# A routed expert layer whose chunks run expert by expert in turns, with one chunk per partition in its order tables, and the last four weight splits behind the table doublings

**Profile.** The page is one execution under the profiler, slowest core; times in us unless marked ns, Lnnn a source line. Parts: engine busy times, 40 slices in busy tenths (PEclk is TensorE's granted clock), DMA queues, the critical chain, the costliest instruction groups (busy, mean ns, idle before and its releaser), DMA issues.

```text
span 816.8 us, 11653 instructions
## 1 busy us (share of the span) xinstructions
PE 753.5 (92%) x3905; PEld 616.6 (75%) x3905; DVE 663.2 (81%) x1572; ACT 540.6 (66%) x926; POOL 141.9 (17%) x138
## 2 busy tenths in 40 slices
PE   9791376999999998989999999999999999999998
PEld 8540365888888646868888888888888887999997
DVE  4689967899937689999899899978777778877775
ACT  3763122344434368878899899889999997665663
POOL 0077771000000254643044000000000000000000
PEclk9996588899999999999999999999999999999999
DMA  9775622689976512413032112112221210000000
GB/s 309 292 259 184 205 88 82 194 269 284 280 220 192 165 39 66 90 31 103 23 102 80 41 39 62 45 44 47 54 46 46 52 26 0 15 14 20 14 21 26
DMA packets 81273, 85.15 MB, mean 104 GB/s; under 512 B 7360, under 2 KB 59840, under 8 KB 80960
## 3 DMA queue, kind: packets, MB, share of 16 engines
q1 hardware_dynamic: 76672, 75.87, 31.0%
q0 software_dynamic: 4096, 8.40, 3.6%
q10 hardware_dynamic: 448, 0.17, 0.1%
HBM read 59.12 MB, written 25.30 MB: 103 GB/s over the span
## 4 chain that ended last, share of the span: by engine, by line
PE 79%; DVE 16%; issue 2%; DMA 1%; ACT 1%; SPq 0%; DVEq 0%
PE ps L1846 20%; PE ps L1847 19%; PE ps L1848 19%; PE ps L1969 6%; PE ps L2045 3%; PE ps L2192 3%; DVE hid_lo L1772 2%; PE ps L1862 2%; PE ps L2219 1%; PE ps L1948 1%; PE ps L1939 1%; PE ps L1868 1%; DMA wraw<-w 1%; DVE xn L1447 1%; DVE wc L1167 1%
## 5 line engine op out<-in xcount | busy, mean ns | idle before, releaser
L1772 DVE TENSOR_TENSOR hid_lo<-hid,hid_hi 128x512 fp32r<-128x512 f32 x256 | 175.8, 688 | 44.6 <-ACT hid_hi L887 41.8
L886 ACT ACTIVATE hid<-ps,b_sb 128x512 f32<-128x512 f32 x256 | 176.7, 690 | 44.7 <-PE ps L1848 25.0
L887 ACT ACTIVATE hid_hi<-ps,b_sb 128x512 fp32r<-128x512 f32 x256 | 174.6, 682 | 0.0
L1846 PE MATMUL ps<-hid_hi,w_lo 128*128 128x512 f32 x256 | 101.4, 396 | 4.4 <-DVE hid_lo L1772 4.2
L1846 PE MATMUL ps<-xt_hi,w_lo 128*128 128x512 f32 x256 | 102.7, 401 | 1.4 <-DVE xn L1439 1.4
L1848 PE MATMUL ps<-hid_hi,w_hi 128*128 128x512 f32 x256 | 100.2, 391 | 0.0
L1848 PE MATMUL ps<-xt_hi,w_hi 128*128 128x512 f32 x256 | 100.1, 391 | 0.0
L1847 PE MATMUL ps<-xt_lo,w_hi 128*128 128x512 f32 x256 | 100.0, 391 | 0.0
L1847 PE MATMUL ps<-hid_lo,w_hi 128*128 128x512 f32 x256 | 99.9, 390 | 0.0
L798 ACT ACTIVATE act<-ps 128x512 f32<-128x512 f32 (+1 forms) x57 | 34.0, 597 | 82.6 <-PE ps L1848 82.6
L664 POOL DMA_INDIRECT u_both<-y_slots,slot x56 | 64.9, 1160 | 86.1 <-DVE hid_lo L1772 70.6
(11 more groups left out here) (342 smaller groups left out, 1532.0 us busy)
## 6 DMA issues: line engine op xcount, KB each, us to landing
gate_row<-gates_dram SPq DMA_DIRECT2D x64, 256.0 KB, 4.7
wc<-w_split SPq DMA_DIRECT2D x57, 256.0 KB, 3.6
w_split<-wc SPq DMA_DIRECT2D x8, 768.0 KB, 3.6
x_slots<-prod SPq DMA_DIRECT2D x11, 512.0 KB, 7.2
xc<-x_slots SPq DMA_DIRECT2D x19, 256.0 KB, 4.3
y_slots<-yo SPq DMA_DIRECT2D x19, 256.0 KB, 4.2
wst<-w SPq DMA_DIRECT2D x16, 256.0 KB, 4.4
wd<-w SPq DMA_DIRECT2D x19, 192.0 KB, 2.8
```

Of the source, the lines that this page charges most:

```text
L886: nc.scalar.activation(hid1[:, u % 4], ps[:, u % 4], ACT.Gelu_apprx_tanh, bias=b1_sb[:, u:u + 1])
L887: nc.scalar.activation(hid1_hi[:, u % 4], ps[:, u % 4], ACT.Gelu_apprx_tanh, bias=b1_sb[:, u:u + 1]).then_inc(hid1_done, 1)
L1772: tt(hid1_lo[:, u % 4], hid1[:, u % 4], hid1_hi[:, u % 4].bitcast(F32), sub).then_inc(hid1_lo_done, 1)
L1846: mm(dst, a_lo, b_hi, start=first, stop=False)
```

**Timings so far.**

| | us |
|---|---|
| median of 3 runs | 818.45 |
| the runs | 813.31 to 822.16 |
| profiled execution, time | 818.68 |
| profiled execution, span of the trace | 816.8 |
| granted clock, mean | 0.968 |

**Computes.**

```python
xn = _layernorm(x)
# _L0_attn_ref
A = -exp(log_A_real) + 1j * A_imag; dtA = exp(log_dt)[:, None] * A
Ct = (C_re + 1j * C_im) * (exp(dtA) - 1.0) / A
K = 2.0 * real(einsum('hn,hnl->hl', Ct, exp(dtA[:, :, None] * l)))
y = irfft(rfft(xn, n=2 * L) * rfft(K, n=2 * L))[:, :L]
attn = _layernorm(xn + y + xn * D) * ln_w + ln_b
# _L0_ffn_ref, 8 experts, hidden size 341
top_v, top_i = top_k(einsum('bsd,ed->bse', xn, Wg), 2)
gating = softmax(where(mask, gate_logits, -inf))
hidden = silu(einsum('bsd,ehd->bseh', xn, W1)) * einsum('bsd,ehd->bseh', xn, W2)
ffn = einsum('bsed,bse->bsd', einsum('bseh,edh->bsed', hidden, W3), gating)
x = x + attn + ffn
```

**Change tried.**

1. **Order of chunks.** The chunks are taken in turns: the first of every expert, then the second of every expert, and so on. Three tables of 23 numbers say it: chunk_at (which chunk is q-th), expert_at, blocks_at (how many blocks it needs). DVE computes them with one chunk per partition (chunk_order), PE turns them into one row (three products of 1×23), DVE copies them (chunk_tables). SP reads chunk_at for each x_load and y_store, and blocks_at too for the early loads.
2. **Order on DVE and ACT.** All moments, expm1 and the phases come ahead of scale0; tanh and exp of the states ahead of root0. discretise takes the place of expm1_start behind the top-2 search. angles comes ahead of the wait for weights 2 and 3. w0_low(4) to (7), gates0 and chunk_order come behind the doublings, and ACT's w0_high(6), (7) between k_copy(1) and k_copy(2).
3. **Start of the chunks.** Nothing is loaded for a chunk until all w0_split stores have landed and the tables are there; then rows 0, weights 0, rows 1, weights 1. PE's turn_inputs(0) stands between the khat products, whose banks are 4, 5, 7, 1. Chunk 0 runs like the others; input_low(1, 1) comes ahead of khat_parts and the products.
4. **Products.** EARLY is 6: 12 products in chunk 0 and none ahead of it, so all others are one chunk later.

```diff
-PER_CHUNK, EARLY = 6, 12
+PER_CHUNK, EARLY = 6, 6
...
+                if e == 3:
+                    for i, row in enumerate((skip, ln_w)):
...
             def x_load(q, s):
-                sp.dma_start(xc[:, s], x_slots[bass.ds(q * W, W)].rearrange("(p t) r -> p t r", t=4)).then_inc(xc_in[s], 16)
+                sp.dma_start(xc[:, s], x_slots[bass.ds(chunk(q) * W, W)].rearrange("(p t) r -> p t r", t=4)).then_inc(xc_in[s], 16)
+
+            def x_load_early(q, s):
+                rows = chunk(q) * W
+                sp.wait_ge(blocks_done, sp.value_load(blocks_at[0:1, q:q + 1], min_val=1, max_val=BLOCKS))
+                sp.dma_start(xc[:, s], x_slots[bass.ds(rows, W)].rearrange("(p t) r -> p t r", t=4)).then_inc(xc_in[s], 16)
 
             for s in range(2):
                 sp.wait_ge(w0_stored[s], 16 * E // 2)
-            sp.wait_ge(slots_done, 3)
+            sp.wait_ge(slots_done, 5)
+            sp.wait_ge(blanks_out, 16 * -(-NC // 2))
             for q in range(2):
+                x_load_early(q, q)
                 e = expert(q)
                 for j in range(J0):
                     up_load(e, q, j)
                 down_load(e, q)
-            sp.wait_ge(blanks_out, 16 * -(-NC // 2))
-            sp.wait_ge(blocks_known, 1)
-            sp.wait_ge(blocks_done, sp.value_load(first_blocks[0:1, 0:1], min_val=1, max_val=BLOCKS))
-            x_load(0, 0)
-            sp.wait_ge(blocks_done, BLOCKS)
-            x_load(1, 1)
             sp.wait_ge(khat_mm, M)
             sp.wait_ge(xct_done, 1)
-            x_load(2, 0)
+            x_load_early(2, 0)
...
             for g in range(G):
                 xt_copy(g)
-                if g == 4:
-                    root0(0)
+            act_e.wait_ge(decay_done, 1)
+            nc.scalar.activation(ks[:, 5], ks[:, 4], ACT.Tanh, scale=0.5).then_inc(trig_done, 1)
+            nc.scalar.activation(ks[:, 6], ks[:, 4], ACT.Exp).then_inc(trig_done, 1)
+            root0(0)
             root0(1)
...
+            act_e.wait_ge(w0_lo_done, E)
+            khat_copy(0)
+            khat_copy(1)
+            input_high(0, 0)
+            khat_copy(2)
+            khat_copy(3)
...
-            s_th = expm1_rest()
             w0_low(0)
             w0_low(1)
-            phases(s_th)
+            angles()
             dve.wait_ge(ws_hi_done, 2)
...
-            discretise()
+            discretise_rest()
             w0_low(2)
             w0_low(3)
-            discretise_rest()
-            angles()
-            gates0()
+            base_powers()
+            doublings(0)
+            doublings(1)
             w0_low(4)
             w0_low(5)
-            base_powers()
-            doublings(0)
-            w0_low(6)
-            w0_low(7)
-            doublings(1)
+            chunk_order()
...
-            spectrum_sums()
+            chunk_tables()
+            gates0()
+            spectrum_sums(0)
+            w0_low(6)
+            w0_low(7)
+            spectrum_sums(1)
...
+            pe.wait_ge(order_done, 1)
+            pe.wait_ge(k_copied, 2 * KC - 2)
+            for i in range(3):
+                last = mm(ps[0:1, 6, i * NC:(i + 1) * NC], of_chunk[:, i:i + 1], order_f[:], start=True, stop=True)
+            last.then_inc(order_turned, 1)
```

More of the change, by code:

```diff
@@ L762, in _ @@
             nc.scalar.activation(base[:, 3], base[:, 3], ACT.Exp).then_inc(base_done, 1)
-            for e in range(4, 6):
+            act_e.wait_ge(top2_done, 1)
+            nc.scalar.activation(p2, m2, ACT.Exp).then_inc(top2_exp_done, 1)
+            for n in range(4, 6):
+                spectrum_copy(n)
+            for e in range(2, 4):
                 w0_high(e)
@@ L775, in _ @@
             act_e.wait_ge(spare_out, 16)
-            for c in range(KC):
+            for c in range(2):
+                k_copy(c)
+            for e in range(6, E):
+                w0_high(e)
+            for c in range(2, KC):
                 k_copy(c)
@@ L1084, in _ @@
             stt(wg0_centred[:], ps[:, 4, P:P + E], -1.0 / H, wg0_sb[:], mul, add).then_inc(centred_done, 1)
-            for g in range(5):
-                moments0(g, signal=(g == 3))
+            for g in range(G):
+                moments0(g, signal=(g in (3, G - 1)))
+            dve.wait_ge(ident_done, 2)
+            v = step.mark(nc.vector.reduce_sum(index[:], before[:], AX.X))
+            need(v)
+            step.mark(ts(index[:], index[:], -1.0, float(P - 1), mul, add))
+            expm1_start()
+            phases(expm1_rest())
             scale0(0)
-            for g in range(5, G):
-                moments0(g, signal=(g == G - 1))
             scale0(1)
@@ L1151, in _ @@
-            v = step.mark(nc.vector.reduce_sum(expert_f[:], done, AX.X))
-            need(v)
-            ts(expert_of[:], expert_f[:], float(E - 1), None, ALU.min).then_inc(slots_done, 1)
-            reach = R_(2)[:, 0:BLOCKS - 1]
-            v = step.mark(ts(reach, rank[:, T // BLOCKS::T // BLOCKS, 0], float(W), None, ALU.is_lt))
-            need(v)
-            v = step.mark(nc.vector.reduce_sum(R_(2)[:, BLOCKS:BLOCKS + 1], reach, AX.X))
-            need(v)
-            ts(first_blocks[:], R_(2)[:, BLOCKS:BLOCKS + 1], 1.0, None, add).then_inc(blocks_known, 1)
+            at_start = ps[:, 7, T * E + E:T * E + BLOCKS * E].rearrange("p (b e) -> p b e", e=E)
@@ L1165, in w0_low, with chunk_tables @@
+            def chunk_tables():
+                dve.wait_ge(order_turned, 1)
+                for i, table in enumerate((chunk_at, expert_at, blocks_at)):
+                    nc.vector.tensor_copy(table[0:1], ps[0:1, 6, i * NC:(i + 1) * NC]).then_inc(slots_done, 1)
             def w0_low(e):
@@ L1364, in chunk_hidden @@
                 if is_first(q):
-                    for i in range(EARLY // 3, EARLY):
-                        product(i)
-                    input_low(1, 1)
-                for i in steps[:2]:
+                    steps = range(EARLY + PER_CHUNK)
+                n = len(steps) // 3
+                for i in steps[:n]:
                     product(i)
@@ L1397, in _ @@
             khat_sums(0)
+            input_low(0, 0)
+            nc.vector.memset(hid[64:96, J0 - 1], 1.0).then_inc(ones_row_done, 1)
             khat_sums(1)
-            nc.vector.memset(hid[64:96, J0 - 1], 1.0).then_inc(ones_row_done, 1)
-            input_low(0, 0)
-            khat_parts()
             hidden(0, 0, 0)
             hidden(0, 0, 1)
-            for i in range(EARLY // 3):
-                product(i)
+            input_low(1, 1)
+            khat_parts()
             dve.wait_ge(ones_row_done, 1)
@@ L1934, in _, with khat_product @@
             k_halves = k_t.rearrange("p (c t) h -> p t c h", c=2)
-            for n in range(4):
+            def khat_product(n):
                 m, odd = divmod(n, 2)
@@ L2267, in layout @@
     earlier = (tile[:, None] < tile) & (expert[:, None] == expert)
-    prefix = np.concatenate([earlier, expert[:, None] == np.arange(E)], 1).astype(np.float32)
+    same = expert[:, None] == np.arange(E)
+    prefix = np.concatenate([earlier, same] + [same & (tile[:, None] < b * T // BLOCKS) for b in range(1, BLOCKS)], 1).astype(np.float32)
     d = dict(
```

196 lines of the change are left out of this document (113 added, 83 removed).

**Estimate beforehand.** The prediction saw a DVE queue bounding the kernel up to the first routed chunk, PE afterwards. It summed 6.4 us gained by chunk 2 less 2.3 at the hand-over to 4.1 us: 814.6 us, range 808 to 820.

**After the run.** The kernel now needs 1.1% less time.

| | before | after |
|---|---|---|
| median, us | 821.73 (15 runs) | 811.73 (15 runs) |
| the runs, us | 813.31 to 827.15 | 809.05 to 812.68 |
| profiled execution: time, span, us | 818.68, 816.8 | 811.73, 810.0 |

After takes 0.9888 of before's time (95% interval 0.9865 to 0.9911). The forecast of 814.6 us lies 2.9 us above the median; the range of 808 to 820 holds it. But the gain, 1.1%, is just over the bound of 1%, behind which the prediction saw a chance of only 0.22; the interval reaches from 0.9% to 1.35%, so this side of the bound is partly luck. Two things made it larger than the 4.1 us of the sum: the profiled executions lie 6.8 us apart, and before's median over 15 runs is 3.3 us above that of the three runs which the prediction had.

A forecast was written before the change was run, and what follows sets the result against it.

The forecast's parts named there:

- the bound of 1%: Whole time: 8.2 us from 818.45, about what measurement can tell; chances 0.22 faster by more, 0.06 slower, 0.72 within.
- the 4.1 us of the sum: Whole kernel: 6.4 us gained by chunk 2 less 2.3 us lost before the inverse transform, giving 814.6 us.
- Early work and the DVE queue: DVE up to the finished tables: scales end near 26.9 us, both doublings near 91.8 instead of 105.48, 13.6 us earlier.
- Most of that goes: Behind the doublings: late weights, K copies and order tables put the last low part at 111.8 us, against 87.92 before.
- The first loads: Ahead of chunk 0: rows land at 122.6 us, first up product at 129.5 against 129.22; the start gains nothing.
- Rival (a): 20%: stores land 2 us sooner, khat at full clock, inverse matrix in 5 us; gain 10.2 us, time 808.5.
- The place chain: Ahead of chunk 0: k_t and two khat products done by about 116 us, hidden behind the last stores and rows.
- Chunk 0 to chunk 2: From chunk 0's first up product to chunk 2's second: 17.5 us instead of 24.2, ending 6.4 us earlier, at 147.0.
- the queue place alone: DVE: input_low(1,1), queued behind 12 products, made PE wait 3.99 us before chunk 1; moving it ahead removes that.
- Steady chunks: SP in every chunk: added register loads make 1.5 to 2.3 us per chunk, but over 4 us slack remains; no cost.
- The hand-over: From last chunks to inverse transform: later products delay the inverse matrix's fetch; cost 2.3 us, bounds 0.7 and 4.
- The forecast of the sign: Whole time against 818.45 us: change within 1% most likely (0.72), faster by more 0.22, slower by more 0.06.

The follow-up runs named there:

- high_last: After, with ACT's w0_high(6) and (7) behind all copies of K instead of between them; 806.95 us, ratio 0.9811 to before.
- warm: After, with twelve extra products whose result nobody reads in PE's idle gap ahead of the order tables; 816.06 us, ratio 0.9924 to before.
- warm7: After, with seven extra products whose result nobody reads in PE's idle gap ahead of the order tables; 811.95 us, ratio 0.9893 to before.
- best: high_last, with SP fetching the inverse matrix only behind the output store and the load of a weight piece; 804.17 us, ratio 0.982 to before.
- rows_first: Before, with input_low(1, 1) right behind the third hidden of chunk 0, ahead of the eight products; 822.97 us, ratio 1.0007 to before.
- warm_before: Before, with eleven extra products on PE ahead of the second half of K's products; 818.49 us, ratio 1.0017 to before.
- low_first: After, with w0_low(6) and (7) ahead of the order tables on DVE; 810.44 us, ratio 0.9862 to before.
- natural: After, with the order tables filled with the natural order, expert by expert; 816.34 us, ratio 0.9956 to before.
- early12: After, with EARLY set back to 12; 813.51 us, ratio 0.9928 to before.
- warm_low: After, with seven extra PE products and w0_low(6) and (7) ahead of the order tables; 807.95 us, ratio 0.9858 to before.

**Why the prediction was right, and where it was not.**

- *Early work and the DVE queue*: right. The scales ended at 26.9 us (26.9), the doublings at 91.8 (91.8). That the times agree so closely is partly luck: in the other nine executions of this program the ranks were read 0.3 to 3.1 us earlier.
- *Most of that goes*: right, each link within 1.2 us. w0_high(6) ran at 97.81 (97.9), w0_high(7) ended at 103.07 (101.9), the order tables were turned at 104.19 (103.7), the last low part ended at 112.3 (111.8). high_last shows that the price was the copies' place in ACT's queue.
- *The first loads*: **the failed step.** Forecast 129.5 us for chunk 0, measured 125.07, which is below the 126 under which the prediction called itself wrong. Of the 4.4 us the rows give 1.3 (121.33 instead of 122.6), the transposes and the rest of khat 0.4, and the clock 2.7. From the end of the last low part to the load of the rows took 6.3 us instead of 8.2. Rival (a) had named that, by the five small loads that are gone there; that they are the reason was not tested. The sentence that failed is "The place chain (k_t, two khat products) is done by about 116, so it hides in this". It was costed at the full clock that before's trace has for it, while the clock was lowered only for what came behind PE's wait. In after the half clock was already there in the placing, behind the gap of 7.00 us ahead of the order tables; it took 9.37 us and filled the wait; where the placing was fast (warm, warm7, best) the forecast picture came out: PE waiting for 4.7 to 7.5 us, then 5.3 to 5.9 us for half of khat. So the half clock was put in the wrong place, and as PE had something else to wait for, it was free there.
- *Chunk 0 to chunk 2*: the sum was a little too large (6.7 us forecast, B says 5.85), and the mechanism right only in part. DVE's products put back more than the 0.5 us assumed: PE had waits of 0.20, 0.25, 1.13 and 0.46 us for hidden. The prediction's stress on the queue place alone was too simple: rows_first gives 0, it and EARLY 6 together 4.9 (3.3 at equal clock), and the turns are what lets the rows come in time. The 1.7 us for chunk 0's clock are close to the 1.6 between before and warm_before.
- *Steady chunks*: right. The chunks keep their 7.24 us with a register load more in each x_load and y_store. From the end of the first x_load's issue (118.61 + 0.37) to the next issue at 119.86, with one register load between, it takes 0.88 us. This lies above the floor of about 600 ns for a tensor_load that the Trainium skill gives in "DMA: Bandwidth & Descriptors", section "Latency and other measured facts". The 23 us that the prediction estimated from this floor, if it were on the path of all chunks, did not come.
- *The hand-over*: right sum by luck, wrong parts. 2.3 us forecast, 2.41 measured; the matrix is 1.05 of it, half of what was assumed, and the other 1.4 come from the output copy, the gathers and the normalised sum behind them.
- *The forecast of the sign* rested on before's median of three runs, 818.45 us. Against 821.73 the same 811.73 us is a gain above 1%; against 818.45 it would be 0.8%.

**What to carry to other kernels.**

When two chains meet in front of a stage, cost both at the clock that each will have, and ask of every gap what runs behind it: here a half-clock stretch cost nothing as long as the other chain was later, and a full-clock one gave nothing either. A wait removed at one place of an in-order queue is only gained if nothing of the same length stands behind it; check what the moved work now delays (3.99 us became 1.46 and 3.25). And a blocking wait in a queue that only issues transfers is paid by everything behind it: moving the matrix behind a store and a small load took 1.5 us off C.

**What was not expected of the hardware.**

The same 32 matmuls took 4.88 us in one execution and 7.93 to 9.37 in another. The gap ahead does not decide it: idle times of 0.98 us (high_last, best) go with either, in the same program. Gaps of 6.1 to 7.0 us ahead of the order tables went with 9.37 us in all four executions that have them (after, low_first, natural, early12). Also, seven extra products ahead of the placing gave 4.88 us in warm7 and 8.25 in warm_low. What else the granted clock depends on stays open here. At the very start the granted clock reads 1.00 in both before and warm_before (5 to 9 us), while the same logit products took 1.7 us a group in one and 0.96 in the other. There the durations tell more than the clock row.
